# Group norm of a recurrent mixer: square root on ScalarE and reciprocal on VectorE become one power of -0.5 on GpSimd

## Chip, cores and metric

One Trainium2 chip, one core of it. The time is device microseconds of one launch of the whole program, from the first to the last instruction with what lies around them; smaller is better. The engines are named as in the profile: PE is TensorE (PEld its weight loads), DVE is VectorE, ACT is ScalarE, POOL is GpSimd, and SP is SyncE, which issues DMAs.

## What is computed

The program is one block of a network on x of shape (32, 512, 256): a modulated layer norm, an RWKV-6 mixer with its residual, a second modulated layer norm, and a mixture of 16 experts with its residual. The change lies in the mixer, in the group norm over each head's 64 channels that follows the recurrence (H = N = 4 heads):

```python
        y = wkv6(r, k, v, w, u)
        yh = y.reshape(B, T, N, HEAD)
        mean = yh.mean(-1, keepdims=True)
        var = yh.var(-1, keepdims=True)
        yn = (yh - mean) / jnp.sqrt(var + 1e-05 * N)
        yn = yn.reshape(B, T, C) * gamma + beta
        return yn * g @ Wo.T
```

The mean is taken out ahead of time, by centring the columns of the weight that makes v (the rows of one head sum to zero, and so does y); so the variance is the mean of the squares of y.

## The kernel before

`program` runs five stages one after the other: `setup` (modulation), `lora` (layer norm of x and the small projection of the mixer), `mixer`, `rank` (which tokens each expert takes) and `experts`. Only `mixer` changes.

The mixer is a software pipeline over the 32 sequences of the batch. `pipeline` calls a `step(nxt, cur, mid, old)` for each engine with lags (0, 1, 2, 3): in one step the engines load sequence `nxt`, project `cur` (five inputs W, K, V, R, G), run the recurrence of `mid`, and finish `old` (group norm, output projection, residual, second norm, router logits). Each engine's order is written out by hand in its own `step`, and engines wait for each other by semaphores; an engine runs its instructions strictly in that order, so that a waiting instruction holds up all that stands behind it.

The parts that the change touches, all of them under `if old`:

- PE, line 707: the squares `ysq` of the recurrence's output are summed by head and put into the PSUM tile `SS`, 64 rows of 256 columns (the rows 4 to 31 and 36 to 63 hold no head).
- ACT, line 1215: `std` = sqrt(SS + eps), 64x256. It stands behind the copies of the transposed projection of `cur` (`hs`, line 1209) and ahead of the tanh of `cur` (`tw`, line 1219). The square root needs another function table than tanh and exp.
- DVE, line 985: the reciprocal of `std` in place; then `rs`, its high and low parts (lines 127 and 131), and right behind that the doubling of level 4 of `mid` (lines 959 to 961).
- PE, line 733: `rs` is spread over the channels of its head (tiles `RB0`, `RB1`), and DVE multiplies `ys` by that (line 1000).

POOL's part of a step, in its order: the reordering copy `Hr` and the zeroing of `accm`, then `bam` for `cur` (line 1157, differences of neighbouring tokens), `WoG` for `old` (line 1164), then the additions that make the five projected inputs `x5` of `cur` (helper `add`, line 1135; two instructions for each of W, K, V, R), the power `rstd` for `old` (line 1173, 128x4), the addition of `h2` (line 1176), the two additions of G, and the rest. PE's first projection of `cur`, `tdA` (line 660), waits for the additions of W by `need(pe, x5_done, cur, 2)`; the tanh of it, `tdB`, the decay `d` and K follow from it. DVE writes the addends `tt` (line 922) into a ring of five tiles.

The program already takes powers of -0.5 on POOL, of 128x4 each: `rstd` in `lora` (line 385), and `rstd` and `rr` in the mixer (lines 1173 and 1191).

Of the kernel before, what the change touches and what calls it, by code (L numbers as in the profile page):

```python
# [25 lines left out]
ALU = mybir.AluOpType  # L26
ACT = mybir.ActivationFunctionType
# [8 lines left out]
HD = C // H  # L36
# [35 lines left out]
def need(eng, signal, row, k=None, back=0):  # L72

    value = (signal.per * (row.n - back) + (signal.per if k is None else k)) * signal.unit
    if isinstance(value, int) and value <= 0:
        return
    eng.wait_ge(signal.sem, value)


def settle(eng, keep):  # L80

    eng.sem_inc(keep["passed"], 1)


def need_dma(eng, signals, row, back=0):

    signal = signals[row.odd]
    value = (row.half + 1 - back // 2) * signal.per * 16  # L90
    if isinstance(value, int) and value <= 0:
        return
    eng.wait_ge(signal.sem, value)


def pipeline(eng, total, lags, step):

    most = max(lags)
    head = min(most + 2 + most % 2, total)
    last = total - (total - head) % 2

    def peeled(t):
        rows = [Row(t - g, (t - g) // 2, (t - g) % 2) if 0 <= t - g < total else None for g in lags]
        step(*rows)

    for t in range(head):
        peeled(t)  # L110
    if last > head:
        with eng.Fori(head // 2, last // 2) as turn:
            for u in range(2):
                rows = []
                for g in lags:
                    half = turn + (u - g) // 2
                    rows.append(Row(turn * 2 + (u - g), half, (u - g) % 2))
                step(*rows)
    for t in range(last, total + most):
        peeled(t)  # L120


def high_part(nc, out, src):

    return nc.vector.tensor_copy(out.bitcast(F32R), src)  # L127


def low_part(eng, out, src, high):  # L130
    return eng.tensor_tensor(out.bitcast(F32R), src, high, ALU.subtract)  # L131
# [330 lines left out]
def mixer(nc, ins, dram, keep, NB):  # L462
# [9 lines left out]
    with ExitStack() as ctx:  # L472
        def sb(name, shape, dt=F32):
            return ctx.enter_context(nc.sbuf_tensor(name, shape, dt))

        def sig(name, per=1, unit=1):
            return Signal(ctx.enter_context(nc.semaphore(name)), per, unit)
# [19 lines left out]
        TQ = T // 2  # L497
        selT = sb("selT", [P, 2, CT, P])
        half = sb("halfm", [P, NC])
        eps4 = sb("eps4", [HD, 1])  # L500
# [26 lines left out]
        std = sb("std", [HD, TQ])  # L527
# [31 lines left out]
        tl = Banks(ctx, nc, 6, 2, ["SS", "RB0", "RB1", "WO0", "WO1", "XT0", "XT1", "LG"], "tl")  # L559
# [10 lines left out]
        s_step, rs_step, rs_done, gn_done, wog_done = sig("s_step", 2), sig("rs_step", 2), sig("rs_done"), sig("gn_done", 2), sig("wog_done")  # L570
# [318 lines left out]
        def _(dve):  # L889
# [74 lines left out]
            def step(nxt, cur, mid, old):  # L964
# [14 lines left out]
                if cur:  # L979
                    blend(cur, S_K)  # L980
                if old:
                    tl.wait_drained(dve, old, "SS")

                    tl.wait_filled(dve, old, "RB1", back=1)
                    nc.vector.reciprocal(std[:, :], std[:, :]).then_inc(rs_step.sem, 1)
                    need(dve, rs_step, old, 1)
                    high_part(nc, rs[0:HD, :], std[:, :]).then_inc(rs_step.sem, 1)
                    need(dve, rs_step, old, 2)
                    low_part(nc.vector, rs[HD:P, :], std[:, :], rs[0:HD, :]).then_inc(rs_done.sem, 1)
# [111 lines left out]
                if old:  # L1101
# [15 lines left out]
                                            lrc[:, :].unsqueeze(2).to_broadcast([P, NC, E]), ALU.mult).then_inc(soft.sem, 1)  # L1117

            pipeline(dve, NB, lags, step)

        @block.gpsimd
        def _(pool):
            pool.wait_ge(const_ok.sem, 1)

            def add(row, s):

                slot = X5_SLOT[s]

                if s < 3:
                    pj.wait_filled(pool, row, {0: "R1", 1: "G1b", 2: "V1"}[s], back=1)  # L1130
                else:
                    pj.wait_filled(pool, row, {3: "tdA", 4: "K1"}[s])
                for c in range(CT):
                    pj.wait_drained(pool, row, f"miu{s}{c}")
                    nc.gpsimd.tensor_tensor(x5[:, slot, c, :], tt[:, (2 * s + c) % T_RING, :], hp[:, row.odd, c, 1:T + 1],  # L1135
                                            ALU.add).then_inc(x5_done.sem, 1)

            def step(nxt, cur, mid, old):

                if cur:  # L1140

                    need_dma(pool, H_in, cur)
                    pj.wait_filled(pool, cur, "Ht1", back=1)
                    settle(pool, keep)
                    nc.gpsimd.tensor_copy(Hr[:, :, :, :], Hs[:, cur.odd, :, :].rearrange("p s (i k) -> p i s k", i=4))\
                      .then_inc(Hr_done.sem, 1)
                if mid:

                    need(pool, acc_copied, mid, back=1)
                    settle(pool, keep)  # L1150
                    nc.gpsimd.memset(acc[:, :, :], 0.0).then_inc(acc_zero.sem, 1)
                if cur:
                    need_dma(pool, h_in, cur)

                    pj.wait_drained(pool, cur, "miu41", back=1)
                    for c in range(CT):
                        last = nc.gpsimd.tensor_tensor(ba[:, c, :], hp[:, cur.odd, c, 0:T], hp[:, cur.odd, c, 1:T + 1],
                                                       ALU.subtract)
                    last.then_inc(ba_done.sem, 1)
                if old:  # L1160

                    need_dma(pool, x_in, old)
                    tl.wait_filled(pool, old, "WO1", back=1)
                    nc.gpsimd.tensor_tensor(WoG[:, :, :], Wo[:, :, :], mb[:, old.odd, GA:GA + 1, :].to_broadcast([P, CT, C]),
                                            ALU.mult).then_inc(wog_done.sem, 1)
                if cur:
                    add(cur, S_W)
                    add(cur, S_K)
                    add(cur, S_V)
                    add(cur, S_R)  # L1170
                if old:
                    need(pool, var_done, old)
                    nc.gpsimd.tensor_tensor(rstd[:, :], var[:, :], half[:, :], ALU.pow).then_inc(rstd_done.sem, 1)
                if old:
                    need(pool, h2a_done, old)
                    nc.gpsimd.tensor_tensor(h2[:, :, :], h2[:, :, :], mb[:, old.odd, SB:SB + 1, :].to_broadcast([P, NC, C]),
                                            ALU.add).then_inc(h2_done.sem, 1)
                if cur:
                    add(cur, S_G)
                if cur:  # L1180

                    pj.wait_drained(pool, cur, "R1")
                    lv.wait_filled(pool, cur, "lv1_1", back=1)
                    settle(pool, keep)
                    for c in range(CT):
                        last = nc.gpsimd.tensor_scalar(RF[:, 2, c, :], RF[:, cur.odd, c, :], col[:, BONUS, c:c + 1], None,
                                                       ALU.mult)
                    last.then_inc(ru_done.sem, 1)
                if old:
                    need(pool, msr_done, old)  # L1190
                    nc.gpsimd.tensor_tensor(rr[:, :], msr[:, :], half[:, :], ALU.pow).then_inc(rr_done.sem, 1)
                    tl.wait_drained(pool, old, "LG")
                    settle(pool, keep)
                    nc.gpsimd.tensor_copy(keep["logits"][:, bass.ds(old.n * (NC * E), NC * E)],
                                          lgt[:, :, :].rearrange("p q e -> p (q e)")).then_inc(kept.sem, 1)

            pipeline(pool, NB, lags, step)

        @block.scalar
        def _(act):  # L1200
            act.wait_ge(const_ok.sem, 1)

            def step(nxt, cur, mid, old):
# [8 lines left out]
                if old:  # L1212
                    tl.wait_filled(act, old, "SS")
                    need(act, rs_done, old, back=1)
                    tl.drain(nc.scalar.activation(std[:, :], tl.tile("SS")[0:HD, 0:TQ], ACT.Sqrt, bias=eps4[:, :]), "SS")

                if cur:
                    pj.wait_filled(act, cur, "tdA")
# [3 lines left out]
                    for c in range(CT):  # L1222
                        pj.wait_filled(act, cur, f"tdB{c}")
                        pj.drain(nc.scalar.activation(d[:, cur.odd, c, :], pj.tile(f"tdB{c}")[:, :], ACT.Exp,
                                                      bias=col[:, TDMIU, c:c + 1]), f"tdB{c}")
# [70 lines left out]
                if old:  # L1296
                    need(act, soft, old, 2)
                    nc.scalar.activation(lex[:, :, :], lsh[:, :, :], ACT.Exp).then_inc(exp_done.sem, 1)

            pipeline(act, NB, lags, step)  # L1300


# [591 lines left out]
```

## Time and profile before

| What | us |
|---|---|
| median of 3 runs | 3562.85 |
| lowest and highest run | 3552.46 and 3565.39 |
| the profiled execution, its own time | 3549.62 |
| its span, first to last instruction | 3547.8 |
| busy in the span: PE, DVE, POOL, ACT | 2933.6, 2231.6, 1395.2, 1031.9 |

Mean granted TensorE clock in the span: 0.890 of full speed. Times of the trace are us from the start of the span. The mixer's steps that finish a sequence lie between 372 us (the first square root) and about 2460 us; `rank` and `experts` follow. In the timelines a row gives the start, the busy time, the engine, line and operation, and in brackets the idle time of the engine ahead of it and what ended it. A busy time of several instructions (x2) is theirs together.

### The profile page before, as it was taken

The numbers are of one execution on the slowest core, as the hardware profiler recorded it, in microseconds if no ns is written. First come the engines' busy times: TensorE is split into PE (matmuls) and PEld (weight loads), VectorE is DVE, ScalarE is ACT, GpSimd is POOL, SyncE is SP. The second block draws the span as 40 slices with busy tenths as digits, with TensorE's granted clock in tenths as the row PEclk, the third lists the DMA queues.
The fourth block names the chain that finished last, engine by engine and source line by source line (L and its number), as shares of the span: only waits on it lengthen the run. The fifth ranks groups of instructions, "written<-read, shape, count | busy, mean of one in ns | idle before, by whom it ended". The sixth has DMA issues, their size and how long they took to land. (4 is left out here: it accounts for less than half of the span.)

```text
span 3547.8 us, 89495 instructions
## 1 busy us (share of the span) xinstructions
PE 2933.6 (83%) x36676; PEld 2063.0 (58%) x36676; DVE 2231.6 (63%) x4335; ACT 1031.9 (29%) x1891; POOL 1395.2 (39%) x1064
## 2 busy tenths in 40 slices
PE   4657899898899899899898989984116999999998
PEld 3553555554555555555555555553115888888887
DVE  4554575665565565575565565664755777877875
ACT  3651424333323322332332432432001221221221
POOL 2433334333333333433433343331004565566564
PEclk7888999998999998999998998985557999999999
DMA  4652111211211211111121121113044354354353
GB/s 141 202 178 61 62 48 41 76 47 42 76 42 48 76 42 48 61 56 48 53 64 48 41 76 45 44 57 50 0 15 130 85 124 102 85 119 105 86 116 49
DMA packets 237584, 256.17 MB, mean 72 GB/s; under 512 B 47392, under 2 KB 203440, under 8 KB 237136
## 3 DMA queue, kind: packets, MB, share of 16 engines
q1 hardware_dynamic: 208592, 199.68, 19.0%
q0 software_dynamic: 28672, 51.46, 7.4%
q8 instruction: 294, 4.82, 0.6%
q14 instruction: 26, 0.21, 0.0%
HBM read 154.43 MB, written 96.67 MB: 71 GB/s over the span
## 5 line engine op out<-in xcount | busy, mean ns | idle before, releaser
L1135 POOL TENSOR_TENSOR x<-tt,hpm 128x512 f32<-128x512 f32 x320 | 385.7, 1226 | 611.2 <-DVE tt L922 595.4
L678 PE MATMUL lv<-RF,KG 64*32 64x64 f32 (+1 forms) x20480 | 275.8, 209 | 134.0 <-issue 91.3
L678 PEld LDWEIGHTS lv<-RF,KG 64*32 64x32 f32 x20480 | 246.3, 114 | 211.9 <-issue 205.9
L1763 ACT ACTIVATE logits<-xb,b 128x512 f32<-128x512 f32 x256 | 167.5, 686 | 645.4 <-PE xb L1622 506.8
L131 POOL TENSOR_TENSOR w_low<-w,w_high 128x2048 fp32r<-128x2048 f32 x32 | 156.3, 4883 | 476.5 <-DVE w_high L127 476.5
L922 DVE SCALAR_TENSOR_TENSOR tt<-pj,col,bam 128x512 f32<-128x512 f32 x320 | 233.5, 746 | 96.8 <-PE pj L651 45.4
L1639 PE MATMUL xb<-w_high,h_high 128*128 128x256 f32 x1024 | 292.4, 286 | 0.0
L1639 PE MATMUL xb<-w_high,h_low 128*128 128x256 f32 x1024 | 289.9, 283 | 0.0
L1639 PE MATMUL xb<-w_low,h_high 128*128 128x256 f32 x1024 | 289.9, 283 | 0.0
L651 PE MATMUL pj<-hs,BpP 128*128 128x512 f32 x512 | 255.8, 623 | 16.4 <-ACT hs L1209 16.2
L1622 PE MATMUL xb<-x_high,w_high 128*128 128x512 f32 x512 | 211.5, 413 | 40.9 <-DVE x_low L131 32.7
L1798 POOL DMA_INDIRECT out_dram<-out_rows,token x128 | 218.6, 1707 | 62.9 <-issue 37.2
L1622 PE MATMUL xb<-x_high,w_low 128*128 128x512 f32 x512 | 207.7, 406 | 0.0
L1622 PE MATMUL xb<-x_low,w_high 128*128 128x512 f32 x512 | 207.4, 405 | 0.0
L1639 PEld LDWEIGHTS xb<-w_high,h_low 128*128 128x128 f32 x1024 | 196.6, 192 | 0.0
L1639 PEld LDWEIGHTS xb<-w_high,h_high 128*128 128x128 f32 x1024 | 196.6, 192 | 0.0
L1639 PEld LDWEIGHTS xb<-w_low,h_high 128*128 128x128 f32 x1024 | 196.5, 192 | 0.0
L127 DVE CAST h_high<-logits 128x1024 fp32r<-128x1024 f32 x128 | 167.0, 1304 | 34.1 <-ACT logits L1763 34.1
L959 DVE TENSOR_TENSOR KG<-KG,full 128x512 f32<-128x512 f32 x192 | 147.4, 768 | 64.2 <-PE lv L786 45.4
L651 PEld LDWEIGHTS pj<-hs,BpP 128*128 128x128 f32 x512 | 92.0, 195 | 160.6 <-issue 148.9
L960 DVE TENSOR_TENSOR RF<-RF,full 128x512 f32<-128x512 f32 x192 | 168.9, 880 | 0.0
L131 DVE TENSOR_TENSOR h_low<-logits,h_high 128x1024 fp32r<-128x1024 f32 x128 | 156.8, 1225 | 4.4
(236 smaller groups left out, 6168.1 us busy)
## 6 DMA issues: line engine op xcount, KB each, us to landing
scratch_table<-tbl SPq DMA_DIRECT2D x32, 544.0 KB, 4.3
x<-in_x_dram SPq DMA_DIRECT2D x32, 512.0 KB, 3.6
scratch_hT<-hp SPq DMA_DIRECT2D x32, 512.0 KB, 2.8
hpm<-scratch_hT SPq DMA_DIRECT2D x32, 512.0 KB, 5.6
xm_in<-in_x_dram SPq DMA_DIRECT2D x32, 512.0 KB, 6.1
mb<-scratch_mod SPq DMA_DIRECT2D x32, 512.0 KB, 5.4
out_dram<-xm SPq DMA_DIRECT2D x32, 512.0 KB, 4.4
scratch_table<-mb SPq DMA_DIRECT2D x32, 512.0 KB, 5.8
```

What stands on the lines that cost most here:

```text
L127: return nc.vector.tensor_copy(out.bitcast(F32R), src)
L131: return eng.tensor_tensor(out.bitcast(F32R), src, high, ALU.subtract)
L651: last = nc.tensor.matmul(o, BpP[:, s, c * P:(c + 1) * P], hs[:, :], start=True, stop=True)
L678: last = nc.tensor.matmul(lv.tile(f"{job}{o}")[32 * q:32 * q + 32, at:at + wide], KG[rows, row.odd, c, t0:t0 + 32], R, start=True, stop=True)
L922: pj.drain(nc.vector.scalar_tensor_tensor(out=tt[:, n % T_RING, :], in0=pj.tile(f"miu{s}{c}")[:, :], scalar=col[:, LAM + s, c:c + 1], in1= ...
L959: nc.vector.tensor_tensor(K4[:, :, 0, :], K4[:, :, 0, :], f2[:, :, 1:2].to_broadcast([P, n, L]), ALU.mult)
L960: nc.vector.tensor_tensor(R4[:, :, 1, :], R4[:, :, 1, :], f2[:, :, 0:1].to_broadcast([P, n, L]), ALU.mult)
L1135: nc.gpsimd.tensor_tensor(x5[:, slot, c, :], tt[:, (2 * s + c) % T_RING, :], hp[:, row.odd, c, 1:T + 1], ALU.add).then_inc(x5_done.sem, 1)
L1622: last = nc.tensor.matmul(xb.tile(f"H{g}{f}")[:, 0:TB], w[:, c, f * P:(f + 1) * P].bitcast(F32R), x[:, c, g * TB:(g + 1) * TB].bitcast(F32 ...
L1639: last = nc.tensor.matmul(xb.tile(f"Y{j}")[:, (k % 2) * C:(k % 2 + 1) * C], h[:, f, k * P:(k + 1) * P].bitcast(F32R), w[:, f, :].bitcast(F ...
L1763: xb.drain(nc.scalar.activation(h_raw[:, f // 2 % 2, f % 2, :], xb.tile(f"H{g}{f}")[:, 0:TB], ACT.Gelu, bias=b1[:, mid.odd, f:f + 1]), f"H ...
L1798: pool.indirect_dma_start(out=dram["out"].rearrange("b t d -> (b t) d"), in_=out[:, k, :], in_offset=None, out_offset=bass.IndirectOffsetO ...
```

## The change

ACT adds eps and copies `SS` to SBUF (Identity in the place of Sqrt), POOL takes the power -0.5 of it in place, with a column of -0.5 that is read again for every element, and DVE starts with the split into high and low parts. The wait for `SS` moves from DVE to POOL; DVE's `need(dve, rs_step, old, 1)` now waits for POOL.

```diff
@@ DVE, step @@
                 if old:
-                    tl.wait_drained(dve, old, "SS")
-
                     tl.wait_filled(dve, old, "RB1", back=1)
-                    nc.vector.reciprocal(std[:, :], std[:, :]).then_inc(rs_step.sem, 1)
                     need(dve, rs_step, old, 1)
                     high_part(nc, rs[0:HD, :], std[:, :]).then_inc(rs_step.sem, 1)
@@ POOL, step @@
                 if old:
 
+                    tl.wait_drained(pool, old, "SS")
+                    settle(pool, keep)
+                    nc.gpsimd.tensor_tensor(std[:, :], std[:, :], half[0:HD, 0:1].to_broadcast([HD, TQ]), ALU.pow)\
+                      .then_inc(rs_step.sem, 1)
                     need_dma(pool, x_in, old)
                     tl.wait_filled(pool, old, "WO1", back=1)
                     nc.gpsimd.tensor_tensor(WoG[:, :, :], Wo[:, :, :], mb[:, old.odd, GA:GA + 1, :].to_broadcast([P, CT, C]),
@@ ACT, step @@
-                    tl.drain(nc.scalar.activation(std[:, :], tl.tile("SS")[0:HD, 0:TQ], ACT.Sqrt, bias=eps4[:, :]), "SS")
+                    tl.drain(nc.scalar.activation(std[:, :], tl.tile("SS")[0:HD, 0:TQ], ACT.Identity, bias=eps4[:, :]), "SS")
```

POOL, a step of the mixer with all four sequences, before (`Hr`, `bam` and `x` are work for `cur`, `accm` for `mid`, the others for `old`; the eight additions are those of W, K, V and R):

```order
L1145 COPY Hr<-Hs 128x640
L1151 MEMSET accm 128x512
L1157 TENSOR_TENSOR bam<-hpm 128x512 x2
L1164 TENSOR_TENSOR WoG<-Wo,mb 128x512
L1135 TENSOR_TENSOR x<-tt,hpm 128x512 x8
L1173 TENSOR_TENSOR rstd<-var,halfm 128x4
```

The same place with the change:

```order
L1142 COPY Hr<-Hs 128x640
L1148 MEMSET accm 128x512
L1154 TENSOR_TENSOR bam<-hpm 128x512 x2
L1161 TENSOR_TENSOR std<-std,halfm 64x256
L1165 TENSOR_TENSOR WoG<-Wo,mb 128x512
L1132 TENSOR_TENSOR x<-tt,hpm 128x512 x8
L1174 TENSOR_TENSOR rstd<-var,halfm 128x4
```

The power of `std` stands between `bam` and `WoG`, with all eight additions of `cur` behind it.

ACT, the start of such a step, before:

```order
L1209 ACTIVATE hs<-pj 128x4x128
L1209 ACTIVATE hs<-pj 32x4x128
L1215 ACT_TABLE_LOAD
L1215 ACTIVATE std<-tl,eps 64x256
L1219 ACT_TABLE_LOAD
L1219 ACTIVATE tw<-pj 64x512
```

The same place with the change:

```order
L1210 ACTIVATE hs<-pj 128x4x128
L1210 ACTIVATE hs<-pj 32x4x128
L1216 ACTIVATE std<-tl,eps 64x256
L1220 ACTIVATE tw<-pj 64x512
```

Both table loads are gone from the step; the instruction that drains `SS` stays where it was.

## Rows read from the trace of the kernel before

**Rows 1.** The page: the span in 40 slices, in tenths (PE busy, PEclk granted clock).

```profile
PE   4657899898899899899898989984116999999998
...
PEclk7888999998999998999998998985557999999999
```

**Rows 2.** Stages: stretch, length, busy time of PE, PEld, DVE, ACT, POOL; clock, DMA.

```profile
372.00:2424.00 2052.00, 1854.16 (x29486) 1114.33 (x29486) 1264.42 (x2586) 690.65 (x1321) 759.40 (x632) 0.92 0.17 53
```

**Rows 3.** Waits from 372 to 2424 us: total, times, longest.

```profile
POOL x L1135 <- DVE tt L922: 570.1, 118, 11.3
...
PE lv L678 <- DVE full L961: 38.8, 34, 2.9
```

**Rows 4.** Groups of POOL by form: busy in all, mean ns of one, idle before.

```profile
L1135 POOL TENSOR_TENSOR x<-tt,hpm 128x512 f32<-128x512 f32 x320 | 385.7, 1226 | 611.2 <-DVE tt L922 595.4 <-PE pj L653 12.9 <-issue 2.9
...
L1145 POOL COPY Hr<-Hs 128x640 f32<-128x640 f32 x32 | 23.1, 722 | 29.7 <-DMA Hs<-scratch_lora 25.1 <-issue 3.9
...
L1173 POOL TENSOR_TENSOR rstd<-var,halfm 128x4 f32<-128x4 f32 x32 | 32.5, 1017 | 214.7 <-DVE var L1048 214.7
...
L1194 POOL COPY logits<-lgt 128x64 f32 x26 | 6.1, 236 | 262.2 <-DVE lgt L1104 262.2
```

**Rows 5.** Tile rstd: line, duration in ns (min, median, max).

```profile
L385 POOL TENSOR_TENSOR rstd<-var,half x32: 1006/1006/1049, 34.8 to 244.5; 128x4 f32<-128x4 f32 x32
```

**Rows 6.** Groups of ACT by form: the table loads.

```profile
L1215 ACT ACT_TABLE_LOAD x32 | 41.1, 1283 | 0.6
L1219 ACT ACT_TABLE_LOAD x30 | 38.5, 1283 | 0.5
```

**Rows 7.** Tile std: DVE's reciprocal, duration in ns (min, median, max).

```profile
L985 DVE RECIPROCAL std<-std x32: 1731/1734/1745, 380.3 to 2426.0; 64x256 f32<-64x256 f32 x32
```

**Rows 8.** Timeline of ACT in two steps: the instructions around the square root.

```profile
1302.72 2.04 ACT L1209 ACTIVATE hs<-pj 128x512 f32<-128x512 f32 x2 [1.32 <-PE pj L693]
1304.78 1.28 ACT L1215 ACT_TABLE_LOAD   x1
1306.07 0.47 ACT L1215 ACTIVATE std<-tl,eps 64x256 f32<-64x256 f32 x1
...
1374.01 2.03 ACT L1209 ACTIVATE hs<-pj 128x512 f32<-128x512 f32 x2 [8.04 <-PE pj L693]
```

**Rows 9.** Timeline of POOL in the same two steps.

```profile
1302.23 2.96 POOL L1157 TENSOR_TENSOR bam<-hpm 128x512 f32<-128x512 f32 x2
1305.15 1.72 POOL L1164 TENSOR_TENSOR WoG<-Wo,mb 128x512 f32<-128x512 f32 x1
1308.33 2.59 POOL L1135 TENSOR_TENSOR x<-tt,hpm 128x512 f32<-128x512 f32 x2 [1.45 <-DVE tt L922]
1313.28 2.14 POOL L1135 TENSOR_TENSOR x<-tt,hpm 128x512 f32<-128x512 f32 x2 [2.36 <-DVE tt L922]
...
1367.06 2.04 POOL L1157 TENSOR_TENSOR bam<-hpm 128x512 f32<-128x512 f32 x2
1369.05 1.26 POOL L1164 TENSOR_TENSOR WoG<-Wo,mb 128x512 f32<-128x512 f32 x1
```

**Rows 10.** Timeline of PE in the same two steps: the projections tdA.

```profile
1315.20 3.20 PE L660 MATMUL pj<-x,tdA 128*64 128x512 f32 x4
...
1384.08 1.50 PE L660 MATMUL pj<-x,tdA 128*64 128x512 f32 x3
```

**Rows 11.** Timeline of DVE: the reciprocal and the next doubling.

```profile
1313.71 1.73 DVE L985 RECIPROCAL std<-std 64x256 f32<-64x256 f32 x1
...
1316.25 0.69 DVE L959 TENSOR_TENSOR KG<-KG,full 128x512 f32<-128x512 f32 x1
```

**Rows 12.** Stretches where PE starts again after idle time (columns as rows 2).

```profile
2692.00:2696.00 4.00, 2.67 (x13) 2.68 (x14) 1.49 (x3) 0.00 (x0) 0.00 (x0) 0.50 0.09 36
2696.00:2700.00 4.00, 3.59 (x17) 2.82 (x16) 3.90 (x7) 0.93 (x1) 0.00 (x0) 0.90 0.02 4
2700.00:2704.00 4.00, 4.00 (x19) 3.33 (x18) 3.27 (x2) 3.00 (x5) 2.91 (x1) 1.00 0.00 0
```

## Prediction, made before the changed kernel ran

> **What bounds the kernel now.** I read the slices first. PE is busy nine tenths and more nearly everywhere between the slices of the mixer's start and its end, and its granted clock stays near full there [rows 1]. The stretch of the mixer's steady steps confirms it: of 2052 us PE is busy 1854, DVE 1264, POOL 759 and ACT 691 [rows 2]. So the mixer goes at PE's pace, and the other three have slack: POOL waits 570 us there for VectorE's addends, and PE waits for DVE only 38.8 us in all in the doublings [rows 3]. The reader is to see that work taken from ACT and DVE gives PE little, and that POOL, which looks half idle, works just in time: its additions make PE's next inputs, and they stand in a queue in which one long instruction holds up all the rest.
>
> **What goes.** On ACT two table loads of 1.283 us each in nearly every step, 32 and 30 of them [rows 6]; on DVE 32 reciprocals of 1.734 us [rows 7]. That is 41 + 38 us of ACT and 55 us of DVE. I cost the ACT part at nothing: in these steps the second load is over at about 1307.8, and the tanh that it is for waits for PE's tdA until 1318.4 [rows 8, 10]. I cost the DVE part at nothing too: the doubling behind the reciprocal feeds a PE product that stands behind tdA in PE's order, and PE is covered by that work. If the cover were gone, the bound of the gain is the 38.8 us that PE waits for DVE in all [rows 3]. The Identity has the shape of the square root and takes, by that row, 0.47 us [rows 8].
>
> **What comes: the price of the power.** No row shows a power of 64x256. The nearest are the powers of 128x4: 1.006 us at the least and 1.017 us on the mean [rows 4, 5]. That is the row on which all hangs: four columns take nearly as long as an addition of 512 columns, 1.226 us [rows 4]. How much of the 1.006 us is paid once, and how much per column? POOL's copies give the part that is paid once: 640 columns take 0.722 us and 64 take 0.236 us [rows 4], so 0.00084 us per column and 0.18 us for the rest. Then the power costs (1.006 - 0.18) / 4 = 0.2065 us per column. POOL's instructions show no gain from fewer partitions that I could use, and the new one has 256 columns: 0.18 + 256 x 0.2065 = 53.0 us. The bounds from the same rows: with nothing paid once, 256 x 0.2515 = 64.4 us; with the whole 1.006 us paid once and each further column at the rate of the additions (1.226 / 512 = 0.0024 us), 1.006 + 252 x 0.0024 = 1.6 us. The ends are far apart. I take 53 us, as the row of the power itself is the nearest: a chain of arithmetic for one column that is run again for the next explains a microsecond for four columns better than a microsecond of preparation, which POOL's other instructions do not have (the 64-column copy is done in 0.236 us).
>
> A rule stands against that. The Trainium skill, GPSIMD Engine Reference, section 3.1 "Elementwise — side-by-side cycle accounting", puts a two-input elementwise instruction at about 2.6 cycles of 1.2 GHz per element of a partition. By it, as an estimate, 256 columns would take 0.55 us, and the sum would be that of the second rival below. The trace agrees for additions, 0.0024 us per column [rows 4], and not for the power, whose four columns would be over in 0.01 us and a start.
>
> **Where it lies.** The power stands behind bam and waits for ACT's copy of SS. In the first of two neighbouring steps hs ends at 1302.72 + 2.04 = 1304.76; with no load ahead, the copy ends at 1305.25 [rows 8], just after bam at 1305.19 [rows 9]. So the power starts at 1305.25 and ends at 1305.25 + p. Behind it are WoG, 1.26 us, and the two additions of W, 2.14 us where nothing disturbs them [rows 9], and only then can PE start tdA: at 1308.65 + p, where it now starts at 1315.20 [rows 10]. PE is p - 6.6 us later. In the second step hs ends at 1376.04 [rows 8], the copy at 1376.51, bam long before [rows 9]; tdA could start at 1379.91 + p against 1384.08 [rows 10], p - 4.2 us later. On the mean p - 5.4: what PE has to do ahead of tdA covers a power of about 5 us, and no more.
>
> Everything else that the power holds up is inside that delay. The additions of K, V and R stand behind those of W, but their addends can wait finished in the ring: its fifth tile needs no addition of this step, its sixth the first one, which comes before tdA. DVE waits with its split for the power where it ran the reciprocal, and behind it stands the doubling of level 4, now at 1316.25 [rows 11]; it would follow about 0.8 us after the power, 2.6 us before tdA could start, so it is done when PE asks. SP and its loads wait for nothing new. The step's chain then goes from tdA to the next power as before: the pipeline has no way to hide it, as the next SS stands behind this step's end in PE's order.
>
> One more price: PE would stand idle for some 45 us in each step. Where PE starts again after a long idle time at about 2693 us, its clock is 0.50 of full speed, the lower of its two levels (1.2 of 2.4 GHz), in the stretch from 2692, 0.90 in the next 4 us, and 1.00 after [rows 12]. Four us at half speed do the work of two; I charge 2 us per step, and 0 to 4 as bounds.
>
> **The sum.** 32 sequences are finished, one per step; the last three steps have no tdA, but there DVE's split waits for the power just as directly, and I charge them alike. Each step is 53.0 - 5.4 + 2 = 49.6 us longer, 32 x 49.6 = 1587 us. On the profiled execution's own 3549.6 us that gives 5137 us, about **5140 us**, 45% slower. (That execution lies 13 us under the median of the three runs; beside the uncertainty of p this is nothing.) Bounds of this case: a part paid once of 0.236 us, the whole small copy, gives p = 49.5 us, with no charge for the clock 32 x 44.1 = 1411, so 4961 us; p = 64.4 us with 4 us for the clock gives 32 x 63.0 = 2016, so 5566 us.
>
> **Rivals.**
> 1. *The power takes several columns at once.* Then four columns cost as much as eight or sixteen, and the microsecond says little of 256. For it: arithmetic that waits on itself leaves room for other columns. Against it: no row shows it. Eight at a time: 0.18 + 32 x 0.826 = 26.6 us, 32 x (26.6 - 5.4 + 2) = 742, so 4292 us. Sixteen at a time: 13.4 us, 32 x 10.0 = 320, so 3870 us.
> 2. *The power is cheap, and the kernel is not slower.* The microsecond is preparation, 256 columns take about 1.6 us, and POOL hides it: it decides below some 5 us, that is, under 0.02 us per column, a tenth of what I take. For it: POOL waits for addends right behind WoG, so that the additions of W would hardly move (1308.65 + 1.6 = 1310.3 for their end, against 1310.9 now [rows 9]). Against it: the small copy shows no such preparation. The time would be 3550 us, less at most the 38.8 us for which PE waits for DVE: 3511 to 3555, and mostly no change. The rule of the GPSIMD page is this rival.
> 3. *The table loads stay*, and the change does not do what it says. The order of ACT's instructions with the change has none in these steps, so I give it no chance of its own; as the loads lie ahead of an idle time of ACT, it would move the sum by little.
>
> **Chances and range.** Serial columns, the forecast: 0.60, nearest in kind to the only row of a power. Several at once: eight 0.12, sixteen or more 0.11. Cheap: 0.17. What a measurement of this kernel can tell from no change is about 0.5%, 18 us. Of the cheap case 0.05 is faster by more than that, as it takes half of the bound, 0.11 the same, 0.01 slower; so faster 0.05, same 0.11, slower 0.84. The range leaves the cheap case out and goes from sixteen at a time to the upper bound of the forecast: 3870 to 5566 us. The forecast's own range is 4961 to 5566.
>
> **What would show it.** Right: a power of some 53 us on POOL; the mixer's step some 116 us long (66.0 + 49.6) instead of (2426.0 - 380.3) / 31 = 66.0 [rows 7]; in the waits, DVE's split waiting for POOL's power over 40 us each time, and PE's tdA waiting for POOL's additions about as long; PE's clock at half after each such gap; stages behind the mixer unchanged. Wrong: a power under 5 us; then PE's tdA starts as now and the time stays. A power of 10 to 30 us with the delay p - 5.4 per step would say that the place was right and only the price was wrong. A delay much under that, with a long power, would say that the chain from the power through the additions to tdA is not what sets the step.

## The result, and the profile after

| What | before | changed |
|---|---|---|
| median, us | 3564.12 (4 runs, 3552.46 to 3566.46) | 4673.82 (4 runs, 4668.58 to 4679.53) |
| span of the profiled execution, us | 3547.8 | 4668.5 |

The ratio is 1.3122, 95% interval 1.3088 to 1.3156: slower by 31%. It lies in the stated range (3870 to 5566 us), but about 470 us under the forecast itself and below the forecast's own range (4961 to 5566 us).

The slices of the changed kernel's page stand against [rows 1], with POOL's row beside them:

```profile
PE   5676655666655566665555666655652139999998
...
POOL 3436777566676766667676666667654016665565
PEclk7888877787877778788777878777775569999999
```

In the mixer PE falls from nine tenths to five and six, POOL stands at six and seven. The stages say where the time lies; the columns are those of [rows 2]:

```profile
372.00:3506.00 3134.00, 1830.70 (x29489) 1101.14 (x29487) 1345.47 (x2556) 607.29 (x1259) 2052.23 (x662) 0.78 0.11 35
```

The mixer's steady stretch grew from 2052 to 3134 us, with as much PE work in it as before (1854 and 1831 us). It begins at the same time in both kernels (ACT's first `std` at 373.9 us before, at 373.8 now), and from the experts' first product to the end it is 850 us before (from 2697.4) and 845 now (from 3823.8). So the loss is idle time of PE in the mixer. The tile `std` gives the new instruction (duration in ns, least, median, most):

```profile
L1216 ACT ACTIVATE std<-tl,eps x32: 418/426/470, 373.8 to 3507.5; 64x256 f32<-64x256 f32 x32
L1161 POOL TENSOR_TENSOR std<-std,halfm x32: 41120/41472/41570, 374.4 to 3508.1; 64x256 f32<-64x256 f32 x32
L127 DVE CAST rs<-std x32: 915/1280/1355, 415.6 to 3549.4; 64x256 fp32r<-64x256 f32 x32
L131 DVE TENSOR_TENSOR rs<-std,rs x32: 419/1197/1371, 416.9 to 3550.7; 64x256 fp32r<-64x256 f32 x32
```

The power takes 41.35 us on the mean, 32 times: 1323 us of POOL. ACT has no table load left in a step. The waits of the mixer, in total, times and longest, show who stands behind it:

```profile
PE pj L660 <- POOL x L1132: 1090.8, 30, 38.2
DVE rs L127 <- POOL std L1161: 1031.4, 31, 37.2
...
POOL x L1132 <- DVE tt L922: 288.3, 60, 7.0
```

PE waits for POOL's additions at tdA (L660) 30 times, 36.4 us each on the mean; DVE waits for the power at its split 31 times. And POOL waits for DVE's addends 288 us where it was 570 [rows 3], as they now lie ready. One step in POOL's timeline, against [rows 9]:

```profile
1284.94 41.12 POOL L1161 TENSOR_TENSOR std<-std,halfm 64x256 f32<-64x256 f32 x1 [7.52 <-ACT std L1216]
1326.04 1.26 POOL L1165 TENSOR_TENSOR WoG<-Wo,mb 128x512 f32<-128x512 f32 x1
1327.26 6.05 POOL L1132 TENSOR_TENSOR x<-tt,hpm 128x512 f32<-128x512 f32 x4
1335.94 2.50 POOL L1132 TENSOR_TENSOR x<-tt,hpm 128x512 f32<-128x512 f32 x2 [2.63 <-DVE tt L922]
```

and in PE's, against [rows 10]:

```profile
1290.83 1.54 PE L678 MATMUL lv<-RF,KG 64*32 64x32 f32 x128 [0.98 <-DVE full L961]
1330.10 3.67 PE L660 MATMUL pj<-x,tdA 128*64 128x512 f32 x4 [37.73 <-POOL x L1132]
```

The reader sees the queue at work: the power ends at 1326.06, WoG and four additions (W and K, their addends long done) follow without a gap, and tdA starts at 1330.10, when the two of W are through.

### The profile page after: what moved, and what is told of

The parts are those of the page before. It is cut to its first block and busy times, and to the rows that moved or that the text cites. A ratio compares the mean times of both kernels' runs of the same rounds, so it can differ in the third digit from the quotient of the medians.

```text
span 4668.5 us, 89489 instructions
## 1 busy us (share of the span) xinstructions
PE 2905.7 (62%) x36676; PEld 2045.9 (44%) x36676; DVE 2310.1 (49%) x4303; ACT 945.2 (20%) x1827; POOL 2729.1 (58%) x1096
## 5 line engine op out<-in xcount | busy, mean ns | idle before, releaser
L1161 POOL TENSOR_TENSOR std<-std,halfm 64x256 f32<-64x256 f32 x32 | 1323.3, 41353 | 103.7 <-ACT std L1216 103.6
L660 PE MATMUL pj<-x,tdA 128*64 128x512 f32 x128 | 113.9, 1043 | 1091.1 <-POOL x L1132 1091.1
L1132 POOL TENSOR_TENSOR x<-tt,hpm 128x512 f32<-128x512 f32 x320 | 404.6, 1287 | 326.7 <-DVE tt L922 313.6
L127 DVE CAST rs<-std 64x256 fp32r<-64x256 f32 x32 | 41.5, 1297 | 1073.2 <-POOL std L1161 1073.2
L660 PEld LDWEIGHTS pj<-x,tdA 128*64 128x64 f32 x128 | 23.3, 212 | 1133.9 <-issue 988.3
L131 POOL TENSOR_TENSOR w_low<-w,w_high 128x2048 fp32r<-128x2048 f32 x32 | 156.0, 4876 | 474.9 <-DVE w_high L127 474.9
L1220 ACT ACTIVATE tw<-pj 64x512 f32<-64x512 f32 x32 | 18.9, 591 | 1490.9 <-PE pj L660 1490.9
L651 PE MATMUL pj<-hs,BpP 128*128 128x512 f32 x512 | 267.6, 647 | 18.7 <-ACT hs L1210 18.5
L959 DVE TENSOR_TENSOR KG<-KG,full 128x512 f32<-128x512 f32 x192 | 173.0, 901 | 69.4 <-PE lv L786 45.6
```

What stands on the lines that cost most here:

```text
L651: last = nc.tensor.matmul(o, BpP[:, s, c * P:(c + 1) * P], hs[:, :], start=True, stop=True)
L660: last = nc.tensor.matmul(pj.tile(job)[0:hi - lo, :], w[:, c, lo:hi], x5[:, X5_SLOT[s], c, :], start=(c == 0), stop=(c == CT - 1))
L959: nc.vector.tensor_tensor(K4[:, :, 0, :], K4[:, :, 0, :], f2[:, :, 1:2].to_broadcast([P, n, L]), ALU.mult)
L1161: nc.gpsimd.tensor_tensor(std[:, :], std[:, :], half[0:HD, 0:1].to_broadcast([HD, TQ]), ALU.pow)\
```

## Experiments

Seven kernels, each compared with runs of the kernel before on the same chip. Two ways were open by which a long power could hold the step: POOL's queue (the additions behind it are late) and DVE's wait for its result (the doubling of level 4 behind the split is late). And the price was known at two sizes only, 4 columns and 256.

### No power at all

```diff
-                    tl.wait_drained(pool, old, "SS")
-                    settle(pool, keep)
-                    nc.gpsimd.tensor_tensor(std[:, :], std[:, :], half[0:HD, 0:1].to_broadcast([HD, TQ]), ALU.pow)\
-                      .then_inc(rs_step.sem, 1)
...
-                    need(dve, rs_step, old, 1)
+                    tl.wait_drained(dve, old, "SS")
```

> The changed kernel without the power: ACT's Identity stays, nothing on POOL, DVE splits the Identity's output (the norm is left out, so the output is another). Theory (what went from ACT and DVE was beside PE's path): 3511 to 3553 us, that is the 3549.6 us of the profiled kernel before, less at most the 38.8 us for which PE waited for DVE. Rival (table loads and reciprocal were on the path): less (2 x 1.283 + 1.734) x 32 = 138 us, about 3412 us.

Measured: 3547.23 us against 3556.81, ratio 0.9983 (0.9967 to 0.9999). That is about all that the change could have given with a power that costs nothing: some 10 us, 0.2%. The rival, 138 us less, falls. The tile `std` of this kernel:

```profile
L1212 ACT ACTIVATE std<-tl,eps x32: 417/469/470, 370.8 to 2426.4; 64x256 f32<-64x256 f32 x32
L127 DVE CAST rs<-std x32: 280/809/994, 378.7 to 2426.9; 64x256 fp32r<-64x256 f32 x32
```

DVE no longer has the reciprocal, but the split (L127 and L131) takes longer: 0.81 and 1.20 us on the median where it took 0.285 and 0.419. In 30 of the 32 steps it now falls beside POOL's additions; in the two where POOL is idle it takes 0.28 and 0.42 us. On the mean that is 1.3 us a step of the 1.73 us that the reciprocal gave back, so this run does not show what 1.73 us of DVE would be worth by themselves.

### The table loads alone

```diff
-                    tl.drain(nc.scalar.activation(std[:, :], tl.tile("SS")[0:HD, 0:TQ], ACT.Sqrt, bias=eps4[:, :]), "SS")
+                    tl.drain(nc.scalar.activation(std[:, :], tl.tile("SS")[0:HD, 0:TQ], ACT.Identity, bias=eps4[:, :]), "SS")
```

> The kernel before with Identity in the place of the square root, the reciprocal kept (the root is left out): only the table loads go. Theory (ACT waits for PE's tdA behind the loads anyway): within 15 us of the kernel before. Rival (the loads were on the path): 32 x 2.57 = 82 us less.

Measured: 3558.88 us against 3555.20, ratio 1.0006 (0.9989 to 1.0023): no difference. The reciprocal is there as before:

```profile
L985 DVE RECIPROCAL std<-std x32: 1731/1732/1745, 380.7 to 2433.5; 64x256 f32<-64x256 f32 x32
```

So 62 table loads, 80 us of ACT, were worth nothing that the interval shows, as ACT waits for tdA behind them.

### The power on 16, on 64 and on all columns, on half the rows

```diff
-nc.gpsimd.tensor_tensor(std[:, :], std[:, :], half[0:HD, 0:1].to_broadcast([HD, TQ]), ALU.pow)
+nc.gpsimd.tensor_tensor(std[:, 0:16], std[:, 0:16], half[0:HD, 0:1].to_broadcast([HD, 16]), ALU.pow)
```

and the same with 64 columns, and with `std[0:32, :]`, 32 partitions of all 256 columns.

> The changed kernel with the power on 16 of the 256 columns (the power of the others is left out). Theory (a price per column, 0.16 us, and 0.36 us once, from the 41.35 us of 256 columns and the 1.01 us of 4): a power of 2.9 us, under the 4.7 us that PE's work ahead of tdA covers, so the same time as the kernel without the power, within 10 us. Rival (a power at this place costs by its waits, whatever its size): over 40 us more than that kernel, above one us per step.

> The changed kernel with the power on 64 of the 256 columns (the power of the others is left out). Theory (0.36 us and 0.16 us per column): a power of 10.6 us; the step is longer by 10.6 - 4.7 = 5.9 us less up to 1.75 us, so 3680 to 3740 us. Rival (the price is paid by the instruction, not by the column): 41 us and the time of the changed kernel.

> The changed kernel with the power on 32 of the 64 partitions, all 256 columns (the power of the other rows is left out). Theory (price by columns, whatever the partitions): 41.4 us and 4670 us as in the changed kernel. Rival (price by elements): 20.9 us and 4670 - 32 x 20.5 = 4015 us.

The power in the three kernels, in this order (ns, least, median, most):

```profile
L1161 POOL TENSOR_TENSOR std<-std,halfm x32: 2888/2889/3338, 373.2 to 2438.0; 64x16 f32<-64x16 f32 x32
```

```profile
L1161 POOL TENSOR_TENSOR std<-std,halfm x32: 10512/10744/10960, 374.9 to 2559.8; 64x64 f32<-64x64 f32 x32
```

```profile
L1161 POOL TENSOR_TENSOR std<-std,halfm x32: 41115/41198/41565, 372.2 to 3511.4; 32x256 f32<-32x256 f32 x32
```

With the 1.006 us of four columns [rows 5] and the 41.12 us of 256 the least times make a line: (2.888 - 1.006) / 12 = 0.157 us per column, (10.512 - 2.888) / 48 = 0.159, (41.120 - 10.512) / 192 = 0.159. About 0.37 us is paid once. Half the partitions change nothing: 41.1 us, and 4674.66 us in all, the time of the changed kernel. So the price goes in proportion to the columns, and both a price by elements and eight or sixteen columns at once fall: with eight at once, 16 columns would have cost no more than two such groups, 0.18 + 2 x 0.826 = 1.83 us by the prediction's terms, and they took 2.888. Up to four columns at once is not excluded, as all four sizes are multiples of four.

The times: 64 columns took 3695.30 us, ratio 1.0391 (1.0346 to 1.0436), inside what was expected. 16 columns took 3563.38 us, ratio 1.0016 (0.9994 to 1.0037). Against the kernel without a power on the same chip that is 16 us more, where at most 10 were expected; by the two intervals it could be some 6 to 26 us, so the power is not wholly hidden, but that the bound of 10 was missed is not clear. On the mean over 30 steps tdA starts 10.0 us after ACT's copy in this kernel and 8.9 us in that one, and the stretch from tdA to the next copy gives back 0.7 us of that (57.1 against 57.8).

### A dead power beside the old code

The kernel before with all that it had, and on POOL at the place of the change a power of 64x256 on other data, which nobody reads:

```diff
+                    need(pool, kept, old, back=1)
+                    if mid:
+                        need(pool, acc_zero, mid)
+                    if cur:
+                        need(pool, ba_done, cur)
+                    settle(pool, keep)
+                    nc.gpsimd.tensor_tensor(std2[HD:P, :], std2[HD:P, :], half[HD:P, 0:1].to_broadcast([HD, TQ]), ALU.pow)\
+                      .then_inc(dead.sem, 1)
+                    need(pool, dead, old)
```

> The kernel before, with square root and reciprocal as they were, and beside them a power of 64x256 on POOL at the place of the change, on data that nobody reads; POOL waits for its own instructions before and after it. Theory (the queue: what stands behind the power on POOL is late): the power starts when bam is done, in one of two steps 7 us earlier than in the changed kernel; tdA is 35 and 30 us late, so 32 x 32.7 less up to 2 us a step: 4530 to 4600 us. Rival (it is DVE's wait for the power's result that holds the step): DVE waits for nothing new here, so 3550 to 3600 us.

Measured: 4569.98 us, ratio 1.2851 (1.2810 to 1.2891), in the middle of what the queue gives. DVE is free in this kernel; its timeline has reciprocal, split and doubling right behind each other while POOL's power runs:

```profile
1355.87 41.36 POOL L1170 TENSOR_TENSOR std<-std,halfm 64x256 f32<-64x256 f32 x1 [0.18 <-POOL bam L1160]
```

```profile
1363.54 1.73 DVE L988 RECIPROCAL std<-std 64x256 f32<-64x256 f32 x1
1365.31 0.28 DVE L127 CAST rs<-std 64x256 fp32r<-64x256 f32 x1
...
1366.17 0.69 DVE L962 TENSOR_TENSOR KG<-KG,full 128x512 f32<-128x512 f32 x1
```

and still PE stands:

```profile
1364.81 1.32 PE L680 MATMUL lv<-RF,KG 64*32 64x32 f32 x87 [2.44 <-issue]
1400.96 3.67 PE L662 MATMUL pj<-x,tdA 128*64 128x512 f32 x4 [34.83 <-POOL x L1138]
```

```profile
PE pj L662 <- POOL x L1138: 1006.6, 30, 38.6
```

So the queue alone makes nearly all of the loss, 1013 of some 1110 us, though in one of two steps its power starts some 7 us earlier, as it waits for no copy. What costs is what stands behind the power, not who reads it.

### The power behind the additions of W and K

```diff
                     add(cur, S_W)
                     add(cur, S_K)
+                if old:
+                    tl.wait_drained(pool, old, "SS")
+                    settle(pool, keep)
+                    nc.gpsimd.tensor_tensor(std[:, :], std[:, :], half[0:HD, 0:1].to_broadcast([HD, TQ]), ALU.pow)\
+                      .then_inc(rs_step.sem, 1)
+                if cur:
                     add(cur, S_V)
```

> The changed kernel with the power moved in POOL's order behind WoG and the additions of W and K. Theory (both paths hold the step; the queue alone would not explain a loss here): tdA is no longer late, but the power starts about 10 us later, and DVE's split, the doubling of level 4 and PE's RB products wait for it: RB at 1359 us where it stood at 1320, so 39 us a step, less 2: 4700 to 4800 us. Rival (only the additions behind the power count): 3550 to 3650 us.

Measured: 4883.06 us, ratio 1.3731 (1.3688 to 1.3774): the direction was right, the loss 83 us larger than the upper end of what was expected. PE's timeline, and the waits:

```profile
1359.37 1.50 PE L660 MATMUL pj<-x,tdA 128*64 128x512 f32 x3
1361.62 0.59 PE L660 MATMUL pj<-x,tdA 128*64 128x512 f32 x1 [0.75 <-issue]
1362.14 1.98 PE L651 MATMUL pj<-hs,BpP 128*128 128x512 f32 x4
1403.55 1.22 PE L733 MATMUL tl<-rs,selT 128*128 128x256 f32 x4 [39.43 <-DVE rs L131]
```

```profile
DVE rs L127 <- POOL std L1169: 1325.4, 31, 43.5
...
PE tl L733 <- DVE rs L131: 1180.0, 31, 41.0
```

tdA is in time now, at 1359.37, but PE has only one more group of products ahead of RB (L733), which needs the split. The mean step takes 108.2 us against 66.2, 42.0 more. PE's wait at RB is 38.1 us of that on the mean (1180.0 / 31), so some 3 of the power's 41.1 us are covered, more than the 2 us that I had expected. What I had not counted is the clock: outside that wait a step has 17.6 us at the lower of the two levels, where a step of the kernel before has 10.4 (on the mean over 29 steps, from tdA to tdA), and 7.2 us at half speed cost 3.6. So each path by itself can hold the step for nearly the whole power.

## Why the prediction came out as it did

**What bounds the kernel, and what goes.** Right, but for the clock that was read as near full (below). PE sets the pace; the ACT part was costed at nothing and gave 1.0006, and both parts together, with no power in their place, 0.9983, some 10 us of the 38.8 that were the bound.

**The price of the power.** The kind was right, a price that grows with the columns, the size was not: 53.0 us forecast, 41.35 measured on the mean. The mis-sized term is the part that is paid once. I took 0.18 us from the copies, where the power pays 0.37; in the row of four columns the missing 0.19 us went into the price per column (0.2065 instead of 0.159), and the step from 4 to 256 columns multiplied it by 64: 0.19 x 64 = 12 us. That is (53.0 - 41.35) x 32 = 11.65 x 32 = 373 us of the 470. The bound on that term, 0.236 us, was too low as well, and so the forecast's own range missed. The stated range held the time only because its lower end was set for another mechanism, sixteen columns at once; 4674 us lies between what eight at once would give (4292) and the forecast's own range. That it fell inside was luck.

The rule of the Trainium skill, GPSIMD Engine Reference, section 3.1, about 2.6 cycles per element, would have made it 0.55 us, as an estimate. The trace has 0.159 us per column for this operation, as an estimate some 190 cycles of the 1.2 GHz that this section reckons with; for additions it agrees [rows 4].

**The queue.** Right in its path. POOL's additions of W behind the power make tdA late, and the dead power shows it by itself. The cover was put at 5.4 us. On the mean over 30 steps the time from ACT's copy to tdA grew from 7.9 to 45.8 us; 1.3 us of that is only the copy's earlier start, as the load is gone, and the rest, 36.7, is the power less 4.7. Of the 0.7 that is missing most lies behind the power: its end to tdA takes 3.85 us on the mean instead of 3.4, as the two additions of W take 2.54 us where 2.14 were reckoned (2.31 in the kernel with the dead power). DVE's doubling follows 2.7 us after the power, not 0.8, as the split is slower there, but still 1.1 us ahead of tdA.

**The clock.** Here a step failed. Half speed after the gap came as forecast; these are stretches of 4 us, the columns those of [rows 2]:

```profile
1324.00:1328.00 4.00, 0.00 (x0) 0.00 (x0) 1.87 (x2) 0.00 (x0) 4.00 (x3) 0.50 0.00 0
1328.00:1332.00 4.00, 1.90 (x3) 0.66 (x4) 3.97 (x3) 0.00 (x0) 4.00 (x4) 0.50 0.00 0
1332.00:1336.00 4.00, 4.00 (x9) 1.40 (x8) 2.90 (x5) 0.59 (x1) 1.37 (x2) 0.72 0.02 4
1336.00:1340.00 4.00, 3.92 (x137) 2.40 (x136) 3.95 (x6) 0.93 (x2) 2.44 (x2) 1.00 0.01 4
```

But I charged 2 us a step for it, and the stretch from tdA to the next copy became shorter, from 58.85 to 55.80 us on the mean over 30 steps, 1.75 us more than the load that is gone from it. One such stretch of the kernel before and one of the changed kernel, as windows:

```profile
1384.08:1442.49 58.41, 54.24 (x698) 32.21 (x698) 34.98 (x73) 20.80 (x41) 22.43 (x19) 0.94 0.08 27
```

```profile
1330.10:1384.00 53.90, 51.69 (x695) 31.12 (x696) 33.29 (x68) 19.75 (x41) 22.71 (x19) 0.96 0.07 24
```

Over all 30 stretches of each kernel the granted clock, weighted with their lengths, rose from 0.918 to 0.937. With two levels, 0.5 and 1, that is 58.85 x 0.0818 x 2 = 9.6 us at the lower level in a stretch before, and 55.80 x 0.0634 x 2 = 7.1 us now. In the first 8 us behind tdA's start the lower level has 1.7 us before and 4.1 now, so the gap costs 1.2 us there and not 2; in the rest of the stretch it has 7.9 before and 3.0 now. The charge at the start was more than paid back later in the step.

The step of the prediction that failed is its reading that the granted clock stays near full. The row had 0.92 [rows 2], some 10 us of a step at the lower level, so that a change could give some of it back, and the term could have either sign. The 2.5 us less at the lower level are worth 1.3 us of the 1.75. The other 0.5 us is not the clock; it fits PE's idle time in the stretch, which fell from 4.3 to 3.45 us. Instead of +2 us a step, with bounds of 0 to 4, the stretch gave -1.75, which is 3.75 us from the value taken. Why the new kernel falls to the lower level less often was not tried; a gap does not do it by itself, as the kernel with the power behind W and K, whose gap lies at RB, has more time at the lower level than the old one.

Together: 49.6 - 11.65 + 0.7 - 3.75 = 34.9 us a step, 32 x 34.9 = 1117 us; the spans differ by 1120.7.

**The rivals.** Eight or sixteen columns at once, and the cheap power, are excluded by the line through four sizes. The point below which POOL hides a power was put at about 5 us; 10.6 us cost 32 x 4.3 us, and 2.9 us was nearly hidden, not wholly.

## What to carry to other kernels

An engine with much idle time can be on the path by its order: before an instruction is put into its queue, read what stands behind it and when the bound engine asks for that, and take only this much as free time, here some 5 us of a step in which POOL was idle for 40. A price that is read from a tiny instruction and stretched 64 times carries the error of its fixed part 64 times as well; a second size in the trace, or one run of it, is worth more than any reasoning about the first. And take the change's new part away altogether in one run: here it showed that what was to be saved, 80 us of table loads and 55 us of reciprocals, was worth about 10 us.

## What had not been expected of the hardware

DVE's split right behind the power takes 1.28 and 1.20 us on the median where it took 0.285 and 0.419. In the kernel with the power behind W and K it is fast again, 0.28 us; there POOL has nothing to run at that time:

```profile
1402.76 0.28 DVE L127 CAST rs<-std 64x256 fp32r<-64x256 f32 x1 [43.10 <-POOL std L1169]
...
1403.53 0.69 DVE L959 TENSOR_TENSOR KG<-KG,full 128x512 f32<-128x512 f32 x1
```

```profile
1361.59 41.13 POOL L1169 TENSOR_TENSOR std<-std,halfm 64x256 f32<-64x256 f32 x1
1406.43 2.49 POOL L1132 TENSOR_TENSOR x<-tt,hpm 128x512 f32<-128x512 f32 x2 [3.71 <-DVE tt L922]
```

In the changed kernel POOL runs WoG and four additions right then, and these are slower too: 6.05 us for four, where two alone take 2.14 [rows 9]. The Trainium skill, GPSIMD Engine Reference, section 1 "Specifications", says that POOL's SBUF interfaces are shared with VectorE and names contention with instructions in a two-port mode or with two SBUF inputs; the rows agree with a contention of that kind beside POOL's additions, but not beside its power.

In the kernel with the dead power all 32 splits fall beside the power, and each takes 0.284 to 0.286 and 0.419 to 0.420 us, as with POOL idle, though the second of the two instructions reads two tiles of SBUF. The four additions there, with no split beside them, take 4.2 to 4.9 us, against 5.35 to 6.06 in the changed kernel. No run varied this by itself.

The power runs at nearly one price whatever lies beside it (41.1 to 41.6 us), and whether 32 or 64 partitions hold work.
